# Expert biases by VectorE, norm and narrow projection in one block, and stores by tiles, in an eight-layer graph and expert network

**Profiler page.** How to read it: one execution, slowest core, us unless ns; L and a number is a source line. 1 busy time by engine, 2 the same in 40 slices (tenths; PEclk the granted TensorE clock), 3 DMA queues, 4 the chain that set the end, 5 groups by cost and what they waited for, 6 DMA issues and landing times. The chain is left out here.

```text
span 6368.4 us, 92114 instructions
## 1 busy us (share of the span) xinstructions
PE 4744.9 (75%) x23633; PEld 3321.9 (52%) x23634; DVE 3460.6 (54%) x6834; ACT 1720.4 (27%) x4054; POOL 2446.0 (38%) x2744
## 2 busy tenths in 40 slices
PE   5867879745569976766579789999999494455566
PEld 2213435634347743555456667777777352455545
DVE  8988983656752254999758622220112234555533
ACT  0955643411112243111100333332222222100022
POOL 0857965467328634777300000001111301577500
PEclk8998989855559988788679879999999697677678
DMA  0002447322210077999757100014332321233300
GB/s 30 2 10 111 170 150 245 124 33 35 53 34 15 1 258 295 339 322 320 204 174 236 26 15 10 15 45 127 99 101 80 87 99 51 87 101 101 74 15 20
DMA packets 400860, 686.92 MB, mean 108 GB/s; under 512 B 116697, under 2 KB 286574, under 8 KB 396166
## 3 DMA queue, kind: packets, MB, share of 16 engines
q1 hardware_dynamic: 302174, 428.98, 21.2%
q0 software_dynamic: 98304, 255.53, 13.2%
q10 hardware_dynamic: 192, 0.15, 0.0%
HBM read 451.45 MB, written 233.01 MB: 107 GB/s over the span
## 5 line engine op out<-in xcount | busy, mean ns | idle before, releaser
L3231 POOL CAST sagel_piece<-x 128x1600 fp32r<-128x1600 f16 (+1 forms) x75 | 112.3, 1498 | 1640.2 <-DMA x<-counts 1200.0
L511 POOL DMA_INDIRECT back_sorted<-back_space x391 | 397.0, 1015 | 334.2 <-issue 329.5
L928 POOL DMA_INDIRECT wsum_a_rows<-table,edge_src x416 | 417.5, 1004 | 220.1 <-issue 119.7
L942 PE MATMUL wsum_a_ps<-wsum_a_hot,wsum_a_rows 128*128 128x128 f32 x1664 | 316.6, 368 | 244.6 <-DMA wsum_a_rows<-table,edge_src 149.2
L2062 POOL DMA_INDIRECT big<-hgt_table,edge_key x448 | 423.6, 946 | 176.3 <-issue 110.7
L942 PEld LDWEIGHTS wsum_a_ps<-wsum_a_hot,wsum_a_rows 128*128 128x128 f32 x1664 | 290.9, 271 | 270.2 <-DVE big L969 193.5
L511 POOL DMA_INDIRECT own_sorted<-big x256 | 290.6, 1135 | 291.4 <-issue 290.5
L3287 PE MATMUL sagel_ps<-sagel_piece,sagel_high 128*128 128x512 f32 (+1 forms) x1050 | 399.6, 388 | 0.8 <-issue 0.8
L3287 PE MATMUL sagel_ps<-sagel_piece,sagel_low 128*128 128x512 f32 (+1 forms) x1050 | 380.1, 375 | 0.0
L2110 PE MATMUL hgt_s_pq<-big 128*128 x1344 | 248.8, 350 | 175.8 <-DVE hgt_s_tmp L2149 151.5
L716 PE MATMUL cnt_ps<-cnt_hot_s,cnt_hot_d 128*128 128x512 bf16 (+1 forms) x1792 | 324.4, 335 | 67.2 <-DVE cnt_hot_s L698 59.7
(11 more groups left out here) (987 smaller groups left out, 10925.3 us busy)
## 6 DMA issues: line engine op xcount, KB each, us to landing
hgt_edge_values<-big SPq DMA_DIRECT2D x112, 512.0 KB
big<-hgt_edge_values SPq DMA_DIRECT2D x112, 512.0 KB, 4.5
x<-counts SPq DMA_DIRECT2D x75, 400.0 KB, 3.1
x<-counts SPq DMA_DIRECT2D x75, 384.0 KB, 3.1
counts<-big SPq DMA_DIRECT2D x25, 832.0 KB
counts<-big SPq DMA_DIRECT2D x25, 768.0 KB
big<-counts SPq DMA_DIRECT2D x30, 640.0 KB, 6.6
counts_turned<-big SPq DMA_DIRECT2D x30, 640.0 KB
```

Of the source, the lines that this page charges most:

```text
L511: self.nc.gpsimd.indirect_dma_start(self.e.dram, bass.IndirectOffsetOnAxis(ap=self.adr[:, c:c + 1], axis=0), self.rec[:, c, :], None).then ...
L928: nc.gpsimd.indirect_dma_start(rows[n % DEEP][:, u, :], None, table, bass.IndirectOffsetOnAxis(ap=e.src[:, g:g + 1], axis=0)).then_inc(gat ...
L942: mm = nc.tensor.matmul(ps[r.slot % 2][u][:, k * P:(k + 1) * P], rows[r.slot][:, u, k * P:(k + 1) * P], hot[r.slot % 2][:, u, :], start=Tr ...
```

**Timings so far.**

| what | value |
|---|---|
| median of 3 runs | 6384.12 us (6370.35 to 6384.26) |
| the profiled execution: own time, span | 6370.07 us, 6368.4 us |
| busy PE | 4744.9 us (75%) |
| busy VectorE (DVE) | 3460.6 us (54%) |
| busy ScalarE (ACT) | 1720.4 us (27%) |
| busy GpSimd (POOL) | 2446.0 us (38%) |
| granted TensorE clock, mean | 0.831 of full speed |
| HBM traffic | 451.45 MB read, 233.01 MB written |

**Computes.**

```python
def _layernorm(x, axis=-1, eps=1e-05):
    m = jnp.mean(x, axis=axis, keepdims=True)
    v = jnp.var(x, axis=axis, keepdims=True)
    return (x - m) / jnp.sqrt(v + eps)
...
            for ei in range(NUM_EXPERTS):                       # layer 2, E = 4
                g = jnp.where(topk_i == ei, w, 0.0).sum(-1)
                hh = jax.nn.gelu(x @ W1[ei] + b1[ei], approximate=False)
                out = out + g[..., None] * (hh @ W2[ei] + b2[ei])
...
        y = jnp.einsum('enf,efd->end', h, W2) + b2[:, None, :]  # last layer, two of 8 experts
        w_dense = jnp.zeros((N, E), x.dtype).at[jnp.arange(N)[:, None], top_i].add(top_w)
        out = jnp.einsum('ne,end->nd', w_dense, y).reshape(B, S, D)
        out = _layer_norm(out + x, gamma, beta)
        return out
...
    x = x + _L0_gnn_ref(_layernorm(x, axis=-1), ...)
    x = x + _L0_ffn_ref(_layernorm(x, axis=-1)[None], ...)[0]
    x = x + _L1_gnn_ref(_layernorm(x, axis=-1), ...)
    x = x + _L1_ffn_ref(_layernorm(x, axis=-1)[None], ...)[0]
    x = x + _L2_gnn_ref(_layernorm(x, axis=-1), ...)
    x = x + _L2_ffn_ref(_layernorm(x, axis=-1)[None], ...)[0]
    x = x + _L3_gnn_ref(_layernorm(x, axis=-1), ...)
    x = x + _L3_ffn_ref(_layernorm(x, axis=-1)[None], ...)[0]
    return x
```

**Patch.**

1. `add_gated_bias` and its three blocks are gone. The bias rows of the experts are loaded on all partitions, and in `expert_mlps` VectorE first adds the row to the answer in PSUM, into one of three tiles in SBUF, and then adds that, times the gate, to x. The PSUM bank is free after the first of the two.
2. `layer_norm_gate` normalizes, transposes and projects onto 8 or 16 columns in one block, for three layers; the projection of a tile runs two tiles behind its transposes.
3. In the last layer GpSimd adds beta to x while the experts run; then `norm_and_store` goes by tiles: ScalarE normalizes, VectorE multiplies by gamma and adds to x, and the store of five tiles goes out when they are there.
4. The ends of edges as binary digits (`EdgeEnds`) are made beside other work: in the four-head attention beside the store of its table, in the typed one beside the store of the node rows, ahead of the tables. The typed stage's query rows are fetched at the end of the block that writes the tables; buffers trade places for that, and small tiles of that block are cut from the large ones.
5. The output biases of the first and the fifth layer are added to x by GpSimd and VectorE in earlier blocks.

```diff
...
+def layer_norm_gate(nc, kit, nm, x, xt, w, to, needed, loads, bias=None, xn=None):
+
+
+
+    width = w.shape[2]
+    LATE, BANKS = 2, 3
+    with ExitStack() as c:
+        mean, var, tmp, std, rstd, shift = (c.enter_context(nc.sbuf_tensor(f"{nm}_{n}", [P, NT], F32))
+                                            for n in ("mean", "var", "tmp", "std", "rstd", "shift"))
+        st = [c.enter_context(nc.sbuf_tensor(f"{nm}_st{u}", [P, D], F32)) for u in range(0 if xn is not None else U)]
+        ps = [c.enter_context(nc.psum_tensor(f"{nm}_ps{u}", [P, 512], F32)) for u in range(U)]
+        pg = [c.enter_context(nc.psum_tensor(f"{nm}_pg{u}", [P, 512], F32)) for u in range(BANKS)]
+        step, rooted, normed, turned, kept, projected, gated, there = sems(
+            nc, c, nm, "step rooted normed turned kept projected gated there")
+
+        def normal(t):
+            return st[t % U][:] if xn is None else nat(xn)[:, t, :]
+        with nc.Block() as block:
+            @block.sync
+            def _(sp):
+                for dest, src in needed:
+                    sp.dma_start(dest, src).then_inc(there, 16)
+                loads(sp)
+                sp.wait_ge(there, 16 * len(needed))
+
+            @block.vector
+            def _(dve):
+                link, stats = link_on(dve, step), kit.stats
+                link(nc.vector.tensor_tensor(mean[:], stats[:, :, 1], stats[:, :, 4], ALU.add))
+                link(nc.vector.tensor_scalar(mean[:], mean[:], 0.5, None, ALU.mult))
+                link(nc.vector.tensor_tensor(tmp[:], stats[:, :, 1], stats[:, :, 4], ALU.subtract))
+                link(nc.vector.tensor_tensor(tmp[:], tmp[:], tmp[:], ALU.mult))
+                link(nc.vector.tensor_tensor(var[:], stats[:, :, 2], stats[:, :, 5], ALU.add))
+                link(nc.vector.tensor_scalar(var[:], var[:], 1.0 / D, EPS, ALU.mult, ALU.add))
+                link(nc.vector.scalar_tensor_tensor(out=var[:], in0=tmp[:], scalar=0.25, in1=var[:],
+                                                    op0=ALU.mult, op1=ALU.add))
+                dve.wait_ge(rooted, 1)
+                link(nc.vector.reciprocal(rstd[:], std[:]))
+                link(nc.vector.scalar_tensor_tensor(out=shift[:], in0=mean[:], scalar=-1.0, in1=rstd[:],
+                                                    op0=ALU.mult, op1=ALU.mult))
+
+                def take(t):
+                    dve.wait_ge(projected, t + 1)
+                    if bias is None:
+                        ins = nc.vector.tensor_copy(to[:, t, :], pg[t % BANKS][:, 0:width])
+                    else:
+                        ins = nc.vector.tensor_tensor(to[:, t, :], pg[t % BANKS][:, 0:width], bias, ALU.add)
+                    ins.then_inc(gated, 1)
+                for t in range(NT + U):
+                    if t < NT:
+                        if xn is None and t >= U:
+
+                            dve.wait_ge(turned, t - U + 1)
+                        nc.vector.tensor_scalar(normal(t), nat(x)[:, t, :], rstd[:, t:t + 1], shift[:, t:t + 1],
+                                                ALU.mult, ALU.add).then_inc(normed, 1)
+                    if t >= U:
+                        take(t - U)
+
+            @block.scalar
+            def _(act):
+                act.wait_ge(step, 7)
+                nc.scalar.activation(std[:], var[:], ACT.Sqrt).then_inc(rooted, 1)
+                for t in range(NT):
+                    act.wait_ge(turned, t + 1)
+                    nc.scalar.copy(tr(xt)[:, :, t * P:(t + 1) * P], ps[t % U][:, 0:D].rearrange("p (k n) -> p k n", k=2)
+                                   ).then_inc(kept, 1)
+
+            @block.tensor
+            def _(pe):
+                for t in range(NT + LATE):
+                    if t < NT:
+                        pe.wait_ge(normed, t + 1)
+                        if t >= U:
+                            pe.wait_ge(kept, t - U + 1)
+                        for k in range(2):
+                            mm = nc.tensor.transpose(ps[t % U][:, k * P:(k + 1) * P], normal(t)[:, k * P:(k + 1) * P],
+                                                     kit.ident[:])
+                        mm.then_inc(turned, 1)
+                    o = t - LATE
+                    if o >= 0:
+                        if o == 0:
+                            pe.wait_ge(there, 16 * len(needed))
+                        pe.wait_ge(kept, o + 1)
+                        if o >= BANKS:
+                            pe.wait_ge(gated, o - BANKS + 1)
+                        for k in range(2):
+                            mm = nc.tensor.matmul(pg[o % BANKS][:, 0:width], tr(xt)[:, k, o * P:(o + 1) * P], w[:, k, :],
+                                                  start=(k == 0), stop=(k == 1))
+                        mm.then_inc(projected, 1)
...
-                block.gpsimd(beside2)
-    add_projection(nc, "gcn_out", big4, g.w2, nat(x), g.bias2, stats=kit.stats)
+                @block.gpsimd
+                def _(pool):
+                    nc.gpsimd.tensor_tensor(nat(x), nat(x), g.bias2[:, None, :].broadcast_to([P, NT, D]), ALU.add
+                                            ).then_inc(shifted, 1)
+                    beside2(pool)
+                    pool.wait_ge(shifted, 1)
+    add_projection(nc, "gcn_out", big4, g.w2, nat(x), stats=kit.stats)
...
+                dve.sem_inc(taken, U)
                 dve.sem_inc(added, U)
 
                 def body(i, q):
                     with dve.Fori(0, ROUNDS) as j:
                         r = (i * 2 + q) * ROUNDS + j
                         e = i * 2 + q
+                        row = bias[:, ds(e, 1), :].rearrange("p o d -> p (o d)")
                         for u in range(U):
                             t = j * U + u
                             dve.wait_ge(finished, r * U + u + 1)
-                            dve.wait_ge(added, r * U + u + 1)
+
+                            dve.wait_ge(added, r * U + u + U - 1)
+                            nc.vector.tensor_tensor(answer[u % 3][:], out_ps[u], row, ALU.add).then_inc(taken, 1)
                             part = nat(x)[:, ds(t, 1), :].rearrange("p o d -> p (o d)")
                             gate = gates[:, ds(t, 1), ds(e, 1)].rearrange("p o e -> p (o e)")
-                            nc.vector.scalar_tensor_tensor(out=part, in0=out_ps[u], scalar=gate, in1=part,
+                            dve.wait_ge(taken, r * U + u + 1 + U)
+                            nc.vector.scalar_tensor_tensor(out=part, in0=answer[u % 3][:], scalar=gate, in1=part,
                                                            op0=ALU.mult, op1=ALU.add).then_inc(added, 1)
                             if stats is not None and q == 1:
                                 dve.wait_ge(added, r * U + u + 1 + U)
...
             loads = loader(nc, cc, "soft_load",
-                           [(wr[:], chunks(A["L1_ffn_Wr"])), (br[:], row_to_all(A["L1_ffn_br"])), (bo[:], A["L1_ffn_bo"])]
+                           [(bo[:], rows_on_all(A["L1_ffn_bo"]))]
                            + [(t[:].rearrange("p e k -> p (e k)"), columns(A[f"L1_ffn_{n}"])) for n, t in par.items()])
-            layer_norm(nc, kit, "soft_ln", x, xt=b2, loads=loads, measured_before=True)
+            layer_norm_gate(nc, kit, "soft_ln", x, b2, wr, gates[:],
+                            [(wr[:], chunks(A["L1_ffn_Wr"])), (br[:], row_to_all(A["L1_ffn_br"]))], loads, bias=br[:])
...
-        add_projection(nc, "soft_gate", b2, wr, gates[:], br, fresh=True)
         softmax_rows(nc, "soft_sm", gates[:], E)
-        add_gated_bias(nc, kit, "soft_bo", gates, bo[:], x)
         of = lambda name: lambda e: A[name][ds(e, 1), :, :]
         expert_mlps(nc, "soft", b2, E, [Mid(of("L1_ffn_W1"), 2, fc, ACT.Relu, par["b1"], par["v1"]),
                                         Mid(of("L1_ffn_W2"), fc, fc, ACT.Relu, par["b2"], par["v2"])],
-                    of("L1_ffn_Wo"), gates, x, stats=kit.stats)
+                    of("L1_ffn_Wo"), bo, gates, x, stats=kit.stats)
 
 
 BIG = 1e30
...
+    def take(self, dve):
+        nc = self.nc
+        nc.vector.tensor_copy(self.place, self.e.rec[:, :, 1]).then_inc(self.whole, 1)
+        dve.wait_ge(self.whole, 1)
+        for b in range(8):
+            nc.vector.tensor_scalar(self.worth[:, :, b], self.place, 2 ** b if b < 7 else 1024 - P, None, ALU.bitwise_and
+                                    ).then_inc(self.taken, 1)
+        for k, (lo, n) in enumerate(self.parts):
+            dve.wait_ge(self.turned, k + 1)
+            nc.vector.tensor_copy(self.row16[k][0:n, :], self.ps[k][0:n, 0:P]).then_inc(self.copied, 1)
+        dve.wait_ge(self.taken, 8)
+        nc.vector.tensor_scalar(self.e.digits[:, :, 0, :], self.worth, 0.0, None, ALU.not_equal).then_inc(self.there, 1)
+        dve.wait_ge(self.there, 1)
+
+    def rest(self, pool):
+        nc = self.nc
+        nc.gpsimd.memset(self.e.digits[:, :, 1, 7], 0.0).then_inc(self.absent, 1)
```

(171 more changed lines are left out.)

145 lines of the change are left out of this document (56 added, 89 removed).

**After the run.** The kernel now needs 2.2% less time.

| | before | after |
|---|---|---|
| median | 6379.84 us (4 runs, 6370.35 to 6384.26) | 6235.77 us (4 runs, 6233.1 to 6241.91) |
| ratio | | 0.9776, 95% interval 0.9765 to 0.9788 |
| span of the profiled execution | 6368.4 us | 6235.3 us |
| busy PE / VectorE / ScalarE / GpSimd | 4744.9 / 3460.6 / 1720.4 / 2446.0 us | 4642.0 / 3534.9 / 1673.7 / 2468.4 us |

A forecast was written before the change was run, and what follows sets the result against it. The prediction took the kernel as a chain of blocks, each starting when the one before ended on every engine. Savings of -102, -21, -20, -7 and -9 sum to -159; 4 us charged for tails leaves -155: 6229 us, range 6190 to 6270.

The forecast's parts named there:

- The main cause: Gated-bias pass, run three times, goes: about 34 us each for five rounds and the handover, -102 us.
- Its picture of the round: Gated-bias pass: PE and ScalarE hand over 128x8 pieces, a round of five tiles starting 6.83 us after the last.
- which engine was busy: Chain of blocks: a stage that goes saves its whole length, whoever was busy in it.
- The price of the new operation: Experts' loop: VectorE's extra 0.42 us for each of 350 tiles falls in idle time; 4 us charged for tails.
- At 0.65 us a tile on the path: Experts' loop, losing case: add with its wait lies on the path, 228 us back, 6457 us; slower has chance 0.015.
- The end: Last add of experts to span's end: 48 us become about 28 by tiles, -20 us.
- The narrow projections: Projection inside the norm: PE's work stays, only handovers and overlap go, three times about 7, -21 us.
- The typed stage: Last scatter to first gather: digits and query-row stage goes, GpSimd's 10.25 us and the queries' fetch come back, -7 us.
- The two biases and the first attention: Digits moved ahead of first attention, and two bias adds of 6.83 us done by other engines: -9 us.
- Moving work to an idle engine: Any stage: an operation added to an engine that idles there costs next to nothing.

The follow-up runs named there:

- the same masks: Changed kernel with register operations masking, without altering, the memory values that four waits compare with: 6275.39 us, ratio 0.9832.

**Why the prediction was right, and which of its steps were not.**

The time was forecast at 6229 us, between 6190 and 6270, faster; it is 6235.77.

**The main cause.** Three stages that transposed the gates of each tile, multiplied them by the experts' bias rows and added the product to x are gone. In the two traces the stretches from softmax to the experts' weights are 34.0, 34.4 and 32.8 us shorter, 101.2 us, where the prediction had three times 34. With this part alone, in the kernel before, the time fell by 88 us (6380.2 to 6292.0, with 37.4 us taken off for register operations that this run had beside it), so it makes some 60 to 70% of the 144 us. The prediction took the length of a stage from its round, 6.83 us from one start to the next, times five, and that was right. Its picture of the round, TensorE (PE) and ScalarE handing pieces to and fro, was not: PE was busy for most of the stage, at a granted clock of 0.50. Before the change, the eight-expert bias stage (the columns are the stretch, its length, busy time of PE, its weight loads (PEld), VectorE (DVE), ScalarE (ACT) and GpSimd (POOL), then the granted clock as a share of full speed, the DMA share and GB/s):

```profile
3698.00:3732.00 34.00, 29.42 (x75) 17.81 (x75) 14.81 (x50) 5.71 (x25) 0.00 (x0) 0.50 0.00 1
```

The whole stage went, PE's work with it, so the price did not depend on which engine was busy.

**The price of the new operation.** VectorE adds the bias row to each of 350 tiles, 0.42 us each and a wait. The prediction took it to be hidden but for the last tiles, 4 us, from the idle time ahead of each add. With the operation taken out, and the biases left out with it, the experts' three stretches were 5.5 us shorter in sum. At 0.65 us a tile on the path it would have been 228.

**The end.** Last add of the experts to the end of the span: 48.2 us before, 27.8 after, -20.4 where -20 was forecast. Three whole passes of 6.83 us and a store behind them became 50 small operations back to back and a store that runs beside them.

**The narrow projections: -16.9 in place of -21.** The prediction's step was that PE's work stays whole and only handovers and overlap go, three times about 7. PE was indeed busy for 29.75 of 30 to 33 us in each of the new blocks. What was left out is the clock. The same stretches, first before (norm, then projection of the eight gates), then after (four-head, eight-expert and one-expert stage), in the same columns:

```profile
3655.00:3665.00 10.00, 9.13 (x50) 7.06 (x48) 8.25 (x23) 8.49 (x25) 0.00 (x0) 0.79 0.87 6
3672.00:3694.00 22.00, 21.50 (x100) 21.41 (x100) 3.93 (x25) 9.53 (x25) 0.00 (x0) 0.50 0.00 0
```

```profile
1258.00:1289.00 31.00, 29.77 (x150) 29.56 (x150) 12.67 (x52) 9.30 (x25) 0.00 (x0) 0.50 0.08 10
3618.00:3649.00 31.00, 29.75 (x150) 29.55 (x150) 12.56 (x52) 9.30 (x25) 0.00 (x0) 0.50 0.47 37
4865.00:4895.00 30.00, 29.75 (x150) 29.55 (x150) 11.83 (x49) 9.30 (x25) 0.00 (x0) 0.50 0.24 37
```

The norm of before, transposes alone, came up to the clock of 2.4 GHz within its 10 us (a mean of 0.79 of it); the block in which transposes and matmuls of 8 or 16 columns take turns stayed at 1.2 GHz for all its 30 us. So a tile's two transposes hold PE for 0.46 us (3644.39 to 3644.85) where at the higher clock they took 0.33 (3660.89 to 3661.22 in the kernel before). The most was gained, 8.7 us, where the norm also wrote its rows out: VectorE now writes them in place, and ScalarE's second copy for each tile is gone. Twenty-five tiles at 0.13 us are some 3 us a stage (an estimate), more in three stages than the 4 us that are missing, so other terms gave some back. How much of the 4 us is the clock's was not tried.

**The typed stage: -0.7 in place of -7.** The prediction had the stage of digits and query rows go, 22 us, and 15 us come back: GpSimd's 10.25 us for the digits while the node rows are stored, and the fetch of the queries in the tail of the scatters. The 22 went (2497.5 to 2519.3 in the kernel before), but 21.5 came back. The step that failed is the price of what comes back, and most of it is the fetch: from the last scatter to the start of the next stage were 17.3 us before (2480.2 to 2497.5) and 28.6 after (2453.5 to 2482.1), 11.3 more, where 15 leave some 5 beside the 10.25. The tail before, then after, in the columns above:

```profile
2481.00:2498.00 17.00, 0.42 (x2) 0.45 (x3) 0.00 (x0) 0.00 (x0) 0.20 (x1) 0.52 0.47 200
2454.00:2484.00 30.00, 0.00 (x0) 0.00 (x0) 0.00 (x0) 0.00 (x0) 1.33 (x4) 0.51 0.87 303
```

The DMA queues moved 3.4 MB in the one (17 us at 200 GB/s) and 9.1 MB in the other (30 us at 303), while the engines stood all but idle: the fetch, 4.8 MB, lengthened the tail and did not hide in it.

The digits, beside the store of the node rows, lengthened that block by 10.2 us (15.0 to 25.2), so nothing of their 10.25 us was hidden. GpSimd starts 10.3 us after the block's first transpose, when VectorE has made the numbers that it works on, and the block ends with VectorE's own half, one instruction of 8.94 us:

```profile
2221.92 3.41 DVE L2039 TENSOR_SCALAR big<-big 128x448 int32<-128x448 int32 x8
2225.01 8.21 POOL L2052 TENSOR_SCALAR hgt_digits<-big 128x3136 bf16<-128x3136 int32 x1 [7.78 <-DVE big L2039]
...
2226.16 8.94 DVE L2045 TENSOR_SCALAR hgt_digits<-big 128x3584 bf16<-128x3584 int32 x1
```

The same two halves in the kernel before:

```profile
2499.66 5.22 POOL L1982 MEMSET hgt_digits<- 128x448 bf16 x1
2503.01 3.75 DVE L1975 TENSOR_SCALAR hgt_digits<-big 128x3584 bf16<-128x3584 int32 x1
...
2504.53 10.25 POOL L1984 TENSOR_SCALAR hgt_digits<-big 128x3136 bf16<-128x3136 int32 x1
```

VectorE's instruction ended 1.88 us after GpSimd's beside it in both (2235.10 after 2233.22; 2506.76 after 2504.88), so most of its 8.94 us reads as a wait for GpSimd, and some of GpSimd's 10.25 us before as a wait for VectorE. That was not tried by itself. A kernel in which only the expert biases were moved, with the typed stage of before, took 271.2 us from the stage's first transpose to the first score; the changed kernel, with the same masks, took 271.3.

**The two biases and the first attention: -6.5 in place of -9.** The attention's stage gave 6.0 and the fifth layer's bias 6.1, near what VectorE's pass of 6.83 us cost. The first layer's bias was meant to give the same and cost 5.6: the output projection was 6.6 us shorter, the aggregation beside which GpSimd adds it 12.2 us longer. GpSimd's one instruction of 13.7 us held up one subtraction of VectorE for 10.6 us, and TensorE was starved of the rows that come from it. With the add taken away from there the stretch was 10.1 us shorter, and the subtractions took 0.28 us again. With the add cut into 25 instructions none was held for over 0.9 us. Moving work to an idle engine was priced as free; it was free beside the last experts, where no operation of VectorE ran during GpSimd's 13.68 us, and not here.

By its parts the change is worth 140 us, 15 less than forecast; 14 of them are the narrow projections, the typed stage, the three smaller moves and the experts' tails. The medians show 144, the profiled spans 133; stretches that the change doesn't touch differ by up to 5 us from one execution to the next. That the forecast time was off by only 7 us is in part luck: the parts miss by 15, and some 4 us came from such stretches and 4 from a median before that was 6379.84 us in the end, where the forecast started from 6384.12.

**What to carry to other kernels.**

Where blocks wait for each other, price a stage by the distance from its first instruction to the next stage's, not by anyone's busy time, and look for passes whose work an idle engine can take inside a loop that exists already. Before work is moved onto GpSimd, read what VectorE does during those microseconds: a subtraction with both inputs in SBUF waited 10.6 us until GpSimd's instruction had ended, and one operation with a single input in SBUF seems to have waited too, so the best place is one where VectorE idles, and the next best is in small pieces, if GpSimd has the time. Work that is moved beside a store is hidden only from where its inputs are there, and before a fetch is moved into the tail of other transfers, read how busy the queues are there: 4.8 MB lengthened this one by 11.3 us.

**What the runs showed of the hardware that was not expected.**

- **GpSimd and VectorE.** GpSimd's 128x6400 add of two SBUF operands (13.70 us) stopped a VectorE subtraction of two SBUF operands for 10.6 us and left those with one operand in PSUM alone (0.69 us and less each). In 25 pieces it held each for 0.9 us at most, and itself took 20.0 us. The Trainium skill, page "SBUF — State Buffer", section "SBUF: two separate sides", states it so: the port pair that the two share "is an **exclusive lock**, not a bandwidth split", held for the whole instruction by whichever starts first; on VectorE's side it is taken by operations in a two-port performance mode, and by those with two SBUF inputs if the GpSimd operation reads SBUF. The traces agree that the subtraction with two SBUF inputs waits until GpSimd's instruction has ended (10.6 us), and with pieces of 128x256 no longer than 0.9 us.
- **A wait with one SBUF input.** VectorE's 128x3584 comparison of int32, one input in SBUF, took 8.94 us in the changed kernel, begun 1.15 us into GpSimd's instruction of 8.21 us, and 3.75 us in the kernel before, begun 1.87 us ahead of the end of GpSimd's clearing of the other half. Both times it ended 1.88 us after the instruction of GpSimd that was running when it began. That this is the same lock is not shown by a run.
- **A clock that stays low in a busy block.** PE was busy for 29.75 us of 30 to 31 with 50 transposes and 100 matmul passes of 8 or 16 columns, and the granted clock was 0.50 throughout; with transposes alone it rose within 10 us, to a mean of 0.79.
- **Register operations ahead of a matmul.** One mask for each of 448 waits of PE cost 37.4 us, 83 ns each, where PE's weight loads already waited for nothing that the profile shows (74.7 us without the masks, 152.5 with them). In the count stage, with masks on VectorE's and ScalarE's waits alone, they cost nothing that shows (397.5 us in place of 396.8).
